# Normalized rows of two route stages on ScalarE, a table store in five groups, and one load of sorted records

### What is the reference?

```python
x = x + gnn0(layernorm(x), src, dst, edge_weight)      # weighted segment sum, then a linear layer
x = x + moe0(layernorm(x))                             # 8 experts, top 2, softmax of the two scores
x = x + gnn1(layernorm(x), src, dst)                   # two mean convolutions: 2 segment sums
x = x + moe1(layernorm(x))                             # 16 experts, top 2, a closing layernorm

def moe(x):                                            # both, but for sizes
    scores, idx = top_k(x @ Wg + bg, 2)
    return sum(softmax(scores)[:, s] * expert[idx[:, s]](x) for s in (0, 1))
```

### Which lines change?

In both route phases ACT writes the normalized tiles, as one activation with a scale and a bias for each row; DVE first forms the bias (minus mean times inverse deviation) for all tiles in one operation. ACT writes two tiles ahead of its copies. In the first combine phase the loop is unrolled; the square root, the inverse and the normalized tiles of a group of five follow while the next group is being added, and each group is stored by a DMA of its own. The records of the second sort are loaded once, in that combine phase, and both later segment sums read them where they are, so that POOL and ACT wait for nothing at the head of those phases.

```diff
@@ -596,7 +596,6 @@
                     "rec", "zero", "wl", "hot", "seg", "acc", "done"))
                 s_g = [sem(f"g{b}") for b in range(GB)]
                 s_w, s_merge, s_ready = sem("w"), sem("merge"), sem("ready")
-                pool_ready, act_ready = ((s_ready, 1), (s_ready, 2)) if which == 0 else ((s_rec, 16), (s_rec, 16))
                 m = edge_map[which]
                 aside = side(ctx, sem) if side is not None else None
                 TURNS = PAIRS // UN
@@ -645,13 +644,15 @@
                                 sp.wait_ge(s_g[b], t * 16 + 16)
                                 sp.sem_inc(s_done, 1)
-                    sp.dma_start(recs[:, 1:, :], rec_dram[which].rearrange("(p t) c -> p t c", p=P))\
-                        .then_inc(s_rec, 16)
+                    if which == 0:
+                        sp.dma_start(recs[:, 1:, :], rec_dram[0].rearrange("(p t) c -> p t c", p=P))\
+                            .then_inc(s_rec, 16)
                     extra_sp(sp, s_w, relay)
                 @block.gpsimd
                 def _(pool):
-                    pool.wait_ge(*pool_ready)
+                    if which == 0:
+                        pool.wait_ge(s_ready, 1)
                     for t in range(EC):
                         if t % (GB // 2) == 0:
                             at_least(pool, s_done, t - GB // 2)
@@ -668,8 +669,8 @@
                         dve.memset(G[:, :].rearrange("p (t a) -> p t a", a=AW)[:, :, D:AW], 1.0).then_inc(s_zero, 1)
                     if which == 1:
                         dve.memset(acc, 0.0).then_inc(s_zero, 1)
-                    dve.wait_ge(s_rec, 16)
                     if which == 0:
+                        dve.wait_ge(s_rec, 16)
                         ch = Chain(dve, s_merge)
                         code = hot[:, :, :].rearrange("p b j -> p (b j)")[:, 0:EC].bitcast(i32)
@@ -722,7 +723,8 @@
                 @block.scalar
                 def _(act):
-                    act.wait_ge(*act_ready)
+                    if which == 0:
+                        act.wait_ge(s_ready, 2)
                     def turn(t):
                         for h in range(2):
@@ -797,6 +799,8 @@
                 keyf = sb(ctx, f"rt{m}_key", [P, NB, 2])
                 key2 = keyf[:, :, :].rearrange("p t s -> p (t s)")
                 valid = sb(ctx, f"rt{m}_valid", [P, 1])
+                nmr = sb(ctx, f"rt{m}_nmr", [P, NB])
+                s_nmr = sem("nmr")
                 oh = sb(ctx, f"rt{m}_oh", [P, E, C])
                 sc = sb(ctx, f"rt{m}_sc", [P, E, C])
                 oh_row, sc_row = (a[:, :, :].rearrange("p e c -> p (e c)") for a in (oh, sc))
@@ -833,7 +837,17 @@
                 def _(act):
                     pre_act(act, pre, xT)
                     ln_root_act(act, s_var, s_root, 1)
+                    act.wait_ge(s_nmr, 1)
+
+                    def normal(t):
+                        act.activation(rows(acc, t), rows(resid, t), ACT.Identity, bias=nmr[:, t:t + 1],
+                                       scale=stats[:, t:t + 1, 1]).then_inc(s_ln, 1)
+
+                    for t in range(2):
+                        normal(t)
                     for t in range(NB):
+                        if t + 2 < NB:
+                            normal(t + 2)
                         act.wait_ge(s_tp, t + 1)
                         at_least(act, s_gt, t - RG + 1)
                         act.copy(xT[:, t % RG, :], banks[t % RG][:, 0:2 * P]).then_inc(s_tc, 1)
@@ -902,9 +916,9 @@
                     ch = Chain(dve, s_dve)
                     pre_dve(dve, ch, pre)
                     ln_stats_dve(dve, ch, s_var, s_root, st6, 1)
-                    for t in range(NB):
-                        dve.tensor_scalar(rows(acc, t), rows(resid, t), stats[:, t:t + 1, 0], stats[:, t:t + 1, 1],
-                                          ALU.subtract, ALU.mult).then_inc(s_ln, 1)
+                    ch.link(dve.scalar_tensor_tensor(nmr[:, :], stats[:, :, 0], -1.0, stats[:, :, 1],
+                                                     ALU.mult, ALU.mult))
+                    dve.sem_inc(s_nmr, 1)
                     dve.wait_ge(s_iota, 2)
                     ch.link(dve.tensor_copy(names[:, :], names_i[:, :]))
                     ch.link(dve.tensor_scalar(valid[:, :], iota_col[:, :], float(TAIL), None, ALU.is_ge))
@@ -1251,6 +1265,8 @@
                                 at_least(dve, s_agg, (t - 1) * RG + (b + 1))
                                 dve.nop(nofuse=True)
                                 dve.bn_stats(st6[:, b, :], r).then_inc(s_bn, 1)
+                                if m == 0 and t > 0:
+                                    post_dve(dve, ch, post, t - 1, b)
                                 if beta_sb is not None:
                                     dve.tensor_tensor(rows(resid, n), rows(resid, n), beta_sb[:, :], ALU.add)\
                                         .then_inc(post["beta"], 1)
@@ -1261,16 +1277,21 @@
                             dve.bn_aggr(agg[:, b, :], st6[:, b, :]).then_inc(s_agg, 1)
                         dve.wait_ge(s_agg, t * RG + RG)
                         dve.tensor_copy(stats[:, ds(t * RG, RG), :], agg[:, :, :]).then_inc(s_cp, 1)
+                        if m == 0:
+                            dve.wait_ge(s_cp, t + 1)
+                            v = stats[:, t * RG:(t + 1) * RG, 1]
+                            dve.tensor_scalar(v, v, EPS, None, ALU.add).then_inc(post["var"], 1)
                     if m == 1:
                         dve.wait_ge(post["w"], 32)
-                    if to_tokens:
+                    if m == 0:
                         for t in range(NB // RG):
-                            turn(t, t % 2)
-                    else:
-                        turn(0)
-                        with dve.Fori(1, NB // RG) as t:
                             turn(t)
+                        for b in range(RG):
+                            post_dve(dve, ch, post, NB // RG - 1, b)
+                        return
+                    for t in range(NB // RG):
+                        turn(t, t % 2)
                     dve.wait_ge(s_cp, NB // RG)
                     dve.tensor_scalar(stats[:, :, 1], stats[:, :, 1], EPS, None, ALU.add).then_inc(post["var"], 1)
                     dve.wait_ge(post["root"], 1)
@@ -1363,19 +1384,33 @@
         def post0_sems(ctx):
-            p = {k: new_sem(f"post0_{k}") for k in ("var", "root", "ln", "tab")}
+            p = {k: new_sem(f"post0_{k}") for k in ("var", "root", "ln", "tab", "recs")}
             return p
-        def post0_dve(dve, ch, p):
-            ln_rows_dve(dve, p["ln"])
+        def post0_dve(dve, ch, p, g, b):
+            if b == 0:
+                dve.wait_ge(p["root"], g + 1)
+                ch.link(dve.reciprocal(stats[:, g * RG:(g + 1) * RG, 1], stats[:, g * RG:(g + 1) * RG, 1]))
+            n = g * RG + b
+            dve.tensor_scalar(rows(acc, n), rows(resid, n), stats[:, n:n + 1, 0], stats[:, n:n + 1, 1],
+                              ALU.subtract, ALU.mult).then_inc(p["ln"], 1)
         def post0_act(act, p):
-            ln_root_act(act, p["var"], p["root"], 1)
+            for g in range(NB // RG):
+                act.wait_ge(p["var"], g + 1)
+                v = stats[:, g * RG:(g + 1) * RG, 1]
+                act.activation(v, v, ACT.Sqrt).then_inc(p["root"], 1)
         def post0_sp(sp, p, fetch_rows):
-            sp.wait_ge(p["ln"], NB)
-            sp.dma_start(table_view(tab[1]), acc[:, 0:NB * D].rearrange("p (t d) -> p t d", d=D)).then_inc(p["tab"], 16)
-            sp.wait_ge(p["tab"], 16)
+            sp.dma_start(wbuf[:, GAP + 3:GAP + 3 * (EC + 1)].rearrange("p (t f) -> p t f", f=3),
+                         rec_dram[1].rearrange("(p t) c -> p t c", p=P)).then_inc(p["recs"], 16)
+            for g in range(NB // RG):
+                a, e = g * RG, (g + 1) * RG
+                sp.wait_ge(p["ln"], e)
+                sp.dma_start(table_view(tab[1])[:, a:e, :], acc[:, a * D:e * D].rearrange("p (t d) -> p t d", d=D))\
+                    .then_inc(p["tab"], 16)
+            sp.wait_ge(p["tab"], 16 * NB // RG)
+            sp.wait_ge(p["recs"], 16)
         moe_combine(0, post0_dve, post0_act, post0_sp, post0_sems, False)
```

### What does the profiler show before the change?

The page is one execution under the profiler, slowest core; times in us unless marked ns, Lnnn a source line. Parts: engine busy times, 40 slices in busy tenths (PEclk is TensorE's granted clock), DMA queues, the critical chain, the costliest instruction groups (busy, mean ns, idle before and its releaser), DMA issues. The chain is left out here.

```text
span 3306.4 us, 63373 instructions
## 1 busy us (share of the span) xinstructions
PE 2349.6 (71%) x8174; PEld 1496.4 (45%) x8175; DVE 1683.3 (51%) x4754; ACT 849.8 (26%) x3093; POOL 2065.8 (62%) x2135
## 2 busy tenths in 40 slices
PE   2989666666674999993067777787776777479970
PEld 1444333333364677662034444455443444356650
DVE  8778555555553222221555555543555555633338
ACT  1444333333330222221022222222222222112220
POOL 3777677777766777776477777722777777024430
PEclk9999877777775999997578788888888887579995
DMA  1100134434412111111333333312333333431122
GB/s 57 42 2 2 44 127 130 130 130 130 130 31 89 34 33 31 34 33 35 120 114 117 105 117 118 105 47 69 103 105 105 105 105 105 157 109 62 63 74 94
DMA packets 133735, 276.12 MB, mean 84 GB/s; under 512 B 48273, under 2 KB 78587, under 8 KB 130182
## 3 DMA queue, kind: packets, MB, share of 16 engines
q0 software_dynamic: 91616, 195.37, 20.1%
q1 hardware_dynamic: 35158, 72.83, 6.1%
q10 hardware_dynamic: 6864, 6.90, 0.6%
HBM read 237.86 MB, written 37.09 MB: 83 GB/s over the span
## 5 line engine op out<-in xcount | busy, mean ns | idle before, releaser
L661 POOL DMA_INDIRECT seg_table_G<-table,wbuf x1248 | 1184.6, 949 | 555.7 <-issue 357.7
L752 PE MATMUL bank<-seg_table_G,seg_table_hot 128*128 x2640 | 998.9, 513 | 629.5 <-DVE seg_table_hot L695 300.9
L752 PEld LDWEIGHTS bank<-seg_table_G,seg_table_hot 128*128 128x128 f32 x2640 | 545.4, 237 | 1065.9 <-issue 1009.0
L738 ACT ACTIVATE seg_table_wl<-wbuf,minus 128x1 f32 x1320 | 375.7, 294 | 820.7 <-SPq L646 521.5
L702 DVE TENSOR_TENSOR wbuf<-wbuf,bank 128x256 f32 (+1 forms) x1320 | 555.6, 421 | 23.0 <-issue 4.7
L695 DVE TENSOR_SCALAR seg_table_hot<-iota_row,seg_table_wl 128x128 f32<-128x128 f32 x880 | 266.3, 303 | 456.1 <-ACT seg_table_wl L738 447.6
L198 POOL DMA_INDIRECT records<-rec,pos_dst x416 | 405.3, 974 | 126.8 <-issue 126.8
L1124 ACT ACTIVATE ff_hT<-bank,ff_b 128x128 f32<-128x128 f32 x704 | 194.5, 377 | 643.6 <-PE bank L1083 643.6
L1091 PE MATMUL bank<-wbuf,ff_hT 128*128 x1408 | 326.5, 381 | 8.3 <-ACT ff_hT L1124 3.5
L1073 PE MATMUL bank<-wbuf,ff_xT 128*128 x704 | 327.9, 601 | 2.5 <-DVE ff_xT L1137 1.5
L357 PE MATMUL bank<-wbuf 128*128 128x416 f32 x768 | 281.0, 527 | 52.0 <-ACT wbuf L323 52.0
(11 more groups left out here) (240 smaller groups left out, 1961.8 us busy)
## 6 DMA issues: line engine op xcount, KB each, us to landing
seg_table_G<-table,wbuf POOLq DMA_INDIRECT x1248
wbuf<-in_m_w SPq DMA_DIRECT2D x8, 2048.0 KB
wbuf<-in_m_w SPq DMA_DIRECT2D x16, 1024.0 KB, 5.4
slots_y<-ff_y SPq DMA_DIRECT2D x56, 128.0 KB
records<-rec,pos_dst POOLq DMA_INDIRECT x416
table<-wbuf SPq DMA_DIRECT2D x2, 3200.0 KB
tokens_x<-wbuf ACTq DMA_DIRECT2D x10, 640.0 KB
cb_Y<-tokens_y SPq DMA_DIRECT2D x5, 1280.0 KB, 6.0
```

Of the source, the lines that this page charges most:

```text
L661: pool.indirect_dma_start(G[:, a:a + D], None, table[:, :], bass.IndirectOffsetOnAxis(recs[:, t + 1, 0:1].bitcast(i32), 0))\
L738: act.activation(wl[:, b, 1:2], r[:, 2:3], ACT.Identity, bias=minus[:, ds(blk[j], 1)]).then_inc(s_wl, 1)
L752: pe.matmul(banks[b % RES][:, 0:WIDE], hot[:, b, :], G[:, ds(at[j], WIDE)], start=True, stop=True)\
```

### What were the times without the change?

| | |
|---|---|
| median of 3 runs | 3308.83 us (3306.03 to 3310.39) |
| profiled execution, its own time | 3308.12 us |
| profiled execution, span of the trace | 3306.4 us |
| mean granted TensorE clock | 0.829 |
| busy share PE / DVE / ACT / POOL | 71% / 51% / 26% / 62% |
| first combine phase, from its first gather to the issue of the table store | 1551.78 to 1635.26 us |

### What was predicted before the run?

The gain was to come from serial stretches at phase boundaries, not the route stages: 3308.8 - 21.5 (tiles and store) - 6.5 (records) + 1 (route stages), about 3282 us, range 3275 to 3291.

### What happened to the run time?

Run time went down by 0.76%.

The kernel takes 3282.51 us (3281.52 to 3284.07), against 3307.43 us (3305.53 to 3310.39) for the kernel before on the same chips: a ratio of 0.9924, 95% interval 0.9907 to 0.9941, or 24.9 us less. One execution of an experiment further down (straight code, tiles and store at the end) took 11528.6 us; its median, 3298.13 us, would be 3298.04 without it.

What follows compares the result with a forecast made beforehand.

Steps and rivals of the forecast that it cites:

- The tiles behind the last addition: End of first combine phase: twenty of 25 normalized tiles move into DVE's waits for gathers, saving 13.7 us.
- The store: End of first combine phase: only a fifth of the store stays exposed, with barrier about 4 us, not 11.8; saves 7.8.
- The records: Head of both later segment sums: the 4.1 us records load disappears and the earlier start lasts; 2.5 + 4 = 6.5 us.
- The first later sum: First of the two later segment sums: gathers compete with weight loads that had a head start, so only 2.5 us.
- The route phases: Both route stages: relieving DVE gives nothing; the extra bias operation and slower start cost some 0.5 us each, 1 us in all.
- the slower outcome: Route stages: ACT's write, its copy and PE's products in series double the 1.17 us period, about 3340 us; chance slower 0.03.

### Why was the prediction right, and where one step of it was not?

The change took 24.9 us off the time (3307.43 to 3282.51 us), 20.7 of the 24.1 us by which the traces differ in the first combine phase alone. The main cause is the tail of that phase: it used to normalize 25 tiles in a loop after the last addition and then store 3200 KB, with nothing beside either. With this phase alone put back as it was, and the rest of the change kept, the kernel took 3302.84 us, 20.3 us more, and the phase 21.2 us more in its trace.

- **The tiles behind the last addition.** The prediction took 13.7 us for moving twenty of the 25 tiles from behind the last addition to among the additions. The tail itself fell from 15.7 to 1.7 us; the last addition starts 1.1 us later than before, so 13 us are left. Its reason, that they hide in VectorE's waits for gathers, was half of the story. With all 25 tiles and one store still at the end but in straight code the tiles took 9.1 us, not 15.7: in the loop a tile came each 0.635 us for an operation of 0.41 us, in straight code five came in 1.7 us. By the traces straight code gave 8.4 us of the phase's gain and hiding the tiles 5.6; by the times (3302.84, 3298.13 and then 3290.09 us) it was 4.7 and 8.0, so that both are shown, and their sizes only roughly. That the number held although half of its reason was missing is luck: the change took the loops away as well.
- **The store.** That four fifths of the store run under the additions was predicted to give 7.8 us; measured 7.6: the last fifth and the barrier took 4.3 us, the whole store and the barrier 11.8. With one store put back alone the kernel took 3290.09 us, 7.6 us more, and the phase 7.2 us more. The two sizes differ by 7.6 us for 2560 KB; if the time grows evenly with the bytes, an estimate, 2.4 us remain that no smaller store would save. The Trainium skill, DMA: Bandwidth & Descriptors, section on the anatomy of one DMA, gives about 2.0 us of fixed cost, mostly for completion, for a DMA that GpSimd issues; the 2.4 us here, from the sync queue and with the barrier, are near it.
- **The records, the step that was mis-sized.** With the sorted records loaded once and ahead, the gathers no longer wait 4.1 us for them at the head of the two later segment sums. The prediction counted 2.5 us for the first of these and 4 us for the last, since GpSimd's gathers pace both. The first gave 2.3 us. The last gave 1.9, and here the step failed that let the whole earlier start last: the first gather does come 4.0 us earlier in its stretch (101.9 us, not 105.8), but the fourth now runs into VectorE's 5.65 us memset, which clears the accumulator, and took 3.62 us in place of 0.95. With the accumulator cleared on ScalarE instead, that gather took 0.94 us and the stretch was 2.8 us shorter. So an earlier start was partly lost to an overlap that the old wait had kept away. The Trainium skill, SBUF — State Buffer, section on its two separate sides, has VectorE and GpSimd share a pair of ports under an exclusive lock. That the held gather ends 0.89 us after the memset, about a gather's own length, agrees; that the two gathers before it took 0.94 and 0.95 us under the same memset does not. The same page's section on who interferes with whom has VectorE instructions with at most one SBUF input, outside the two-port modes, not contend; this memset reads nothing and yet held a gather, so the measurement decides; no row shows its mode. That the memset is the cause is shown; how it holds just one gather stays open.
- **The first later sum.** Its smaller gain was foreseen, from weights loaded beside its first gathers. The traces are in keeping with it: from the first gather to ScalarE's first use of one passed 7.2 us there (5.9 before, when the weights were issued 3 us ahead of it), 2.8 us in the last sum, which loads no weights. No run took the weights away, so this cause is argued, not shown.
- **The route phases.** For the normalized tiles written by ScalarE the prediction had no gain, and 0.5 us lost in each route phase. A tile on ScalarE took 0.60 us, not the 0.5 estimated; it still fitted beside the 0.37 us copy, and TensorE kept its period of 1.17 us a tile, so the slower outcome that the prediction named (these steps in series, about 3340 us) did not come. From the inverse to the scores 31.6 us passed, before 31.0. With these tiles back on VectorE it was 31.0 again, and the second route phase took 101.0 us, not 102.3; the time, 3281.84 us, is too close to tell.

The mis-sized step cost 2 us in a sum of 27: 24.9 us were gained, not 26.8. The total came out within 1 us of the 3282 us predicted partly by luck, since the kernel before ran 1.4 us faster beside it (3307.43, not the 3308.83 us that the sum started from).

### What carries over to other kernels?

Look first for what stands alone between the last operand and a barrier: move it, by groups, into waits that the phase already has, and let the stores follow group by group. Price a loop's body by the distance between its turns, not by the operation, and ask what straight code alone would give before crediting the overlap. When a wait is removed, ask what the engine will then run beside: here a memset that used to end unnoticed took back 2.7 us of a wait of 4.1.

### What did the runs show of the hardware that was not expected?

- A gather issued by GpSimd during a 128x6708 memset on VectorE took 3.62 us, and one under the first sum's memset 3.26 us; in all five traces whose last sum starts its gathers under that memset, it is the fourth gather, at 3.61 to 3.63 us, and with the clearing on ScalarE (5.79 us, about as long) it took 0.94 us. Only one gather was held each time; others under the same memset took 0.95 us, and under the memset of the other later sum none was held. Why it is that one stays open.
- The second experts phase, the same code in both kernels, took 290.2 us at a granted clock of 0.97 (with the accumulator cleared on ScalarE) and 294.1 us at 0.96 (the kernel after). Differences of a few us between executions must be traced to a phase before they are put down to a change.
